# Second copies of routed rows replaced by one combined row per token, with the phases of a mixture of experts kept apart

## The diff under test

The second scatter of every group of rows is gone. Phase one now writes its total beside the row in the tile, and scatters both together (262 values) to the second expert's region in a DRAM tensor of its own, `second_rows`. Phase two loads these wide rows, after all scatters of phase one have landed, and has no carry loads. The pipelines of all engines drain at the end of phase one and start again. The normed rows get a buffer of their own, the ring of tiles has 12 places in place of 15, and results are weighted three tiles behind in place of four.

```diff
-BOTH = 20
+WIDE = ROW + D
-RING, RING_LOW = 15, 8
-YRING, YRING_OWN = 9, 5
-CLAG, CLAG2 = 5, 9
-LAGY = 4
+RING, RING_LOW = 12, 4
+LAG = 3
...
-    sums = nc.dram_tensor("first_sums", (XS_ROWS, D), F32, kind="Internal").ap()
+    xs2 = nc.dram_tensor("second_rows", (XS_ROWS, WIDE), F32, kind="Internal").ap()
...
             def load_tile(i):
...
-                sp.dma_start(xt[b][:, 0:n, :], xs[bass.ds(rows[i], n * P), :].rearrange("(p q) r -> p q r", q=n)
+                rows, wide = (xs, ROW) if i < PART else (xs2, WIDE)
+                sp.dma_start(xt[b][:, 0:n, 0:wide], rows[bass.ds(r, n * P), :].rearrange("(p q) r -> p q r", q=n)
                              ).then_inc(tile_in[b], 16)
...
                 if j == PART:
-                    sp.wait_ge(s["pads_done"], 16 * (2 + 3 * E))
+                    sp.wait_ge(s["pads_done"], 16 * (2 + K * E))
+                    for b in range(RING):
+                        sp.wait_ge(tile_out[b], scattered(max(range(b, PART, RING))))
+                load_tile(j)
...
-                if on(j, CLAG, PART):
-                    load_carry(j - CLAG)
-                if j == PART + CLAG2:
-                    wait_sums()
-                if on(j, PART + CLAG2, PART):
-                    load_carry(j - CLAG2)
...
             for g in range(G):
-                send_rows(g, 0)
-                if g < BOTH:
-                    send_rows(g, 1)
-            for g in range(BOTH, G):
-                send_rows(g, 1)
+                send_rows(g)
...
-                to, last, col = (sums, XS_ROWS - 1, SLOT2) if i < PART else (out_rows, TOK - 1, NUMBER)
+                to, last, col = (xs2, XS_ROWS - 1, SLOT2) if i < PART else (out_rows, TOK - 1, NUMBER)
+                first = 0 if i < PART else ROW
                 for q in range(quarters(i)):
                     pool.indirect_dma_start(
                         to, bass.IndirectOffsetOnAxis(ap=xt[b][:, q, col:col + 1].bitcast(I32), axis=0),
-                        ys[i % YRING][:, q, :], None, bounds_check=last, oob_is_err=False
+                        xt[b][:, q, first:WIDE], None, bounds_check=last, oob_is_err=False
                         ).then_inc(tile_out[b], 16)
...
# TensorE; ScalarE and VectorE alike
-            for j in range(1, SLOTS + LAGY):
-                if j == 1:
-                    up(0)
-                if on(j, 0, SLOTS):
-                    turn_x(j)
-                if j > 1 and on(j, 1, SLOTS):
-                    up(j - 1)
-                if on(j, LAGY, SLOTS):
-                    turn_y(j - LAGY)
-                if on(j, 2, SLOTS):
-                    down(j - 2)
+            def experts_on(first):
+
+                def there(i):
+                    return first <= i < first + PART
+
+                for j in range(first, first + PART + LAG):
+                    if j == first + 1:
+                        up(first, range(0, 2))
+                    if there(j) and j > 0:
+                        turn_x(j)
+                    if there(j - 1):
+                        up(j - 1, range(2, C) if j == first + 1 else range(C))
+                    if there(j - 3):
+                        turn_y(j - 3)
+                    if there(j - 2):
+                        down(j - 2)
+
+            experts_on(0)
+            experts_on(PART)
...
             def weigh_y(i):
...
                 ready(dve, "y_ps", i)
-                dve.wait_ge(carry_in[i % YRING], i // YRING * 16 + 16)
                 for q in range(n):
-                    y = ys[i % YRING][:, q, :]
-                    m = dve.scalar_tensor_tensor(out=y, in0=bank[7][:, q * P:(q + 1) * P], scalar=xt[b][:, q, gate:gate + 1],
-                                                 in1=y, op0=ALU.mult, op1=ALU.add)
+                    total = xt[b][:, q, ROW:WIDE]
+                    m = dve.scalar_tensor_tensor(out=total, in0=bank[7][:, q * P:(q + 1) * P], scalar=xt[b][:, q, gate:gate + 1],
+                                                 in1=xt[b][:, q, 0:D] if i < PART else total, op0=ALU.mult, op1=ALU.add)
```

More of the change, by code:

```diff
@@ L43 @@
 PHASE = E * STRIDE
-UNUSED = K * PHASE
+UNUSED = PHASE
 XS_ROWS = UNUSED + W
 SKIP = XS_ROWS
-BOTH = 20
+WIDE = ROW + D
 assert NA <= GA * N // W - (E - 1)
@@ L73, in build @@
 def build(nc, x, adj, Wm, a, Wg, bg, W1, b1, W2, b2, out):
-    xs = nc.dram_tensor("routed_rows", (XS_ROWS, ROW), F32, kind="Internal").ap()
-    sums = nc.dram_tensor("first_sums", (XS_ROWS, D), F32, kind="Internal").ap()
+    xs = nc.dram_tensor("first_rows", (XS_ROWS, ROW), F32, kind="Internal").ap()
+    xs2 = nc.dram_tensor("second_rows", (XS_ROWS, WIDE), F32, kind="Internal").ap()
     x_tiles = x.rearrange("g (t p) d -> p (g t) d", p=P)
@@ L88, in build @@
         weights_in = [ctx.enter_context(nc.semaphore(f"weights_in{i}")) for i in range(E)]
-        rows_sent = [ctx.enter_context(nc.semaphore(f"rows_sent{i}")) for i in range(3)]
+        rows_sent = [ctx.enter_context(nc.semaphore(f"rows_sent{i}")) for i in range(2)]
         tile_in = [ctx.enter_context(nc.semaphore(f"tile_in{i}")) for i in range(RING)]
@@ L93, in build @@
         w2_in = [ctx.enter_context(nc.semaphore(f"w2_in{i}")) for i in range(2)]
-        carry_in = [ctx.enter_context(nc.semaphore(f"carry_in{i}")) for i in range(YRING)]
         bank = [ctx.enter_context(nc.psum_tensor(f"bank{i}", [P, 512], F32)) for i in range(8)]
@@ L166, in build @@
         base_i = sb("base_i", [1, KE], I32)
-        pad_rows = sb("pad_rows", [P, ROW])
-        ys_own = sb("ys_own", [P, YRING_OWN, Q, D])
+        pad_rows = sb("pad_rows", [P, WIDE])
+        xn = sb("xn", [P, 2, Q, D])
         spare = Wstage[:].rearrange("p k n -> p (k n)")
@@ L182, in part @@
                 f"p ({' '.join(names)}) -> p {' '.join(names)}", **dict(zip(names, shape)))
-        xt_low = part(RING_LOW, Q, ROW)
+        xt_low = part(RING_LOW, Q, WIDE)
         g_sb = part(C, W)
-        yT = part(3, W)
+        yT = part(2, W)
         X_flat = X[:].rearrange("p n r -> p (n r)")
-        more_xt, more_ys = (RING - RING_LOW) * Q * ROW, (YRING - YRING_OWN) * Q * D
-        xt_high = X_flat[:, 0:more_xt].rearrange("p (b q r) -> p b q r", q=Q, r=ROW)
-        ys_more = X_flat[:, more_xt:more_xt + more_ys].rearrange("p (b q d) -> p b q d", q=Q, d=D)
+        xt_high = X_flat[:, 0:(RING - RING_LOW) * Q * WIDE].rearrange("p (b q r) -> p b q r", q=Q, r=WIDE)
         xt = [xt_low[:, b] for b in range(RING_LOW)] + [xt_high[:, b] for b in range(RING - RING_LOW)]
-        ys = [ys_own[:, b] for b in range(YRING_OWN)] + [ys_more[:, b] for b in range(YRING - YRING_OWN)]
         W1now = sb("W1now", [P, 2, 2, H], F32R)
@@ L329, in _ @@
             sp.wait_ge(s["consts_made"], 1)
-            blank = pad_rows[:].rearrange("p (o r) -> p o r", o=1).to_broadcast([P, Q, ROW])
-            none = pad_rows[:, 0:D].rearrange("p (o r) -> p o r", o=1)
+            blank = pad_rows[:].rearrange("p (o r) -> p o r", o=1).to_broadcast([P, Q, WIDE])
             for g in range(2, G):
                 if g == 8:
-                    sp.dma_start(xs[UNUSED:XS_ROWS, :].rearrange("(p q) r -> p q r", q=Q), blank).then_inc(s["pads_done"], 16)
-                    sp.dma_start(sums[UNUSED:XS_ROWS, :].rearrange("(p q) d -> p q d", q=Q),
-                                 none.to_broadcast([P, Q, D])).then_inc(s["pads_done"], 16)
+                    sp.dma_start(xs[UNUSED:XS_ROWS, :].rearrange("(p q) r -> p q r", q=Q), blank[:, :, 0:ROW]
+                                 ).then_inc(s["pads_done"], 16)
+                    sp.dma_start(xs2[UNUSED:XS_ROWS, :].rearrange("(p q) r -> p q r", q=Q), blank
+                                 ).then_inc(s["pads_done"], 16)
                 if g + AHEAD - 1 < G:
@@ L347, in close_region @@
                                      skip_runtime_bounds_check_because="a region has room for every token and these rows")
-                sp.dma_start(xs[bass.ds(end, n * P), :].rearrange("(p q) r -> p q r", q=n), blank[:, 0:n, :]
+                to, wide = (xs, ROW) if k == 0 else (xs2, WIDE)
+                sp.dma_start(to[bass.ds(end, n * P), :].rearrange("(p q) r -> p q r", q=n), blank[:, 0:n, 0:wide]
                              ).then_inc(s["pads_done"], 16)
-                if k == 1:
-                    sp.dma_start(sums[bass.ds(end, n * P), :].rearrange("(p q) r -> p q r", q=n),
-                                 none.to_broadcast([P, n, D])).then_inc(s["pads_done"], 16)
             sp.wait_ge(s["w1_lo"], E)
@@ L357, in _ @@
             sp.wait_ge(rows_sent[0], 16 * T * GA)
-            rows = {}
             def load_tile(i):
@@ L363, in load_tile @@
                 n = quarters(i)
-                rows[i] = nc.values_load(row_i[0:1, i:i + 1], engines=[sp.engine], min_val=0, max_val=XS_ROWS - W,
-                                         skip_runtime_bounds_check_because="made from whole tiles of the regions")
```

(120 more changed lines are left out.)

## The computation

```python
x = x + gnn(layernorm(x), adj, W, a)
# ffn, on layernorm(x), xf: 8192 x 128
top_w, top_i = jax.lax.top_k(xf @ Wg + bg, 2)
top_w = jax.nn.softmax(top_w, axis=-1)
w_dense = jnp.sum(one_hot(top_i, 8) * top_w[..., None], axis=1)
for e in range(8):
    h = gelu(xf @ W1[e] + b1[e])            # 128 -> 512, exact gelu
    out = out + w_dense[:, e:e + 1] * (h @ W2[e] + b2[e])   # 512 -> 128
x = x + out
```

## The kernel as it stood

| | us |
|---|---|
| median of 3 runs | 485.73 (484.91 to 489.38) |
| the profiled execution's own time | 483.77 |
| its span | 481.4 |
| TensorE (PE) busy | 409.5 |
| VectorE (DVE) busy | 380.1 |
| ScalarE (ACT) busy | 347.4 |
| GpSimd (POOL) busy | 340.4 |
| of which the 128 scatters of rows in the graph part and after it | 129.8 |

### Profiler output for the unedited kernel

One profiled execution on the slowest core, in us unless ns is written; L12 is line 12 of the kernel. 1 busy time (PEld: TensorE's weight loads), 2 busy tenths in 40 slices (PEclk: granted clock), 3 DMA queues, 4 the chain that ended last, 5 costly groups with the idle time before them and its releaser, 6 DMA issues.

```text
span 481.4 us, 10174 instructions
## 1 busy us (share of the span) xinstructions
PE 409.5 (85%) x2466; PEld 343.9 (71%) x2466; DVE 380.1 (79%) x1472; ACT 347.4 (72%) x779; POOL 340.4 (71%) x340
## 2 busy tenths in 40 slices
PE   1777899889989957799979999978999999999930
PEld 1566678778778845587758788977887888789930
DVE  4378989988988887979589788867869888888830
ACT  1487788888778845678868787778878887878710
POOL 3255577777777777777887777776447878777773
PEclk9999999999999995799999999999999999999995
DMA  8764245455443239896899999999479877867820
GB/s 237 229 175 112 67 121 142 134 147 145 135 121 97 80 115 317 198 301 238 264 347 359 361 354 324 344 314 371 173 244 374 306 276 243 305 235 294 307 74 1
DMA packets 74539, 108.09 MB, mean 225 GB/s; under 512 B 10073, under 2 KB 51347, under 8 KB 74480
## 3 DMA queue, kind: packets, MB, share of 16 engines
q1 hardware_dynamic: 47344, 39.90, 29.1%
q10 hardware_dynamic: 18048, 50.34, 27.5%
q0 software_dynamic: 9088, 17.20, 10.8%
HBM read 37.80 MB, written 23.19 MB: 127 GB/s over the span
## 4 chain that ended last, share of the span: by engine, by line
PE 35%; issue 6%; ACT 5%; DVE 5%; DMA 3%; ACTq 2%; POOL 2%; SPq 1%; POOLq 0%; DVEq 0%
PE bank L645 5%; PE bank L643 5%; PE bank L644 5%; PE bank L664 5%; PE bank L662 5%; PE bank L663 4%; PE bank L612 3%; ACT Wstage L817 3%; PE bank L651 2%; ACT X L764 2%; ACTq L291 1%; POOL out_dram L502 1%; DMA ys_own<-routed_rows 1%; ACT Wstage L764 1%; DVE gTl L1340 1%
## 5 line engine op out<-in xcount | busy, mean ns | idle before, releaser
L481 POOL DMA_INDIRECT routed_rows<-X,slot x128 | 129.8, 1014 | 39.8 <-issue 35.9
L817 ACT ACTIVATE Wstage<-bank,bT 128x512 f32<-128x512 f32 (+1 forms) x184 | 107.4, 625 | 10.9 <-DVE gTl L1340 7.5
L1340 DVE TENSOR_TENSOR gTl<-Wstage,gTh 128x1024 fp32r<-128x1024 f32 (+1 forms) x92 | 97.9, 1064 | 3.2
L643 PE MATMUL bank<-xTh,W1now 128*128 128x512 f32 (+1 forms) x184 | 71.7, 389 | 0.6 <-issue 0.6
L662 PE MATMUL bank<-gTh,W2now 128*128 128x512 f32 (+1 forms) x184 | 69.9, 380 | 1.9 <-ACT Wstage L824 1.5
L1338 DVE CAST gTh<-Wstage 128x1024 fp32r<-128x1024 f32 (+1 forms) x92 | 57.5, 625 | 16.7 <-ACT Wstage L817 16.4
L645 PE MATMUL bank<-xTh,W1now 128*128 128x512 f32 (+1 forms) x184 | 67.8, 369 | 0.0
L644 PE MATMUL bank<-xTl,W1now 128*128 128x512 f32 (+1 forms) x184 | 67.6, 367 | 0.0
L664 PE MATMUL bank<-gTh,W2now 128*128 128x512 f32 (+1 forms) x184 | 66.2, 360 | 0.0
L663 PE MATMUL bank<-gTl,W2now 128*128 128x512 f32 (+1 forms) x184 | 65.7, 357 | 0.0
L824 ACT ACTIVATE Wstage<-bank,bT 128x512 f32<-128x512 f32 (+1 forms) x46 | 28.7, 624 | 42.6 <-PE bank L664 31.2
(11 more groups left out here) (188 smaller groups left out, 982.0 us busy)
## 6 DMA issues: line engine op xcount, KB each, us to landing
W1now<-W1hl ACTq DMA_DIRECT2D x44, 512.0 KB
W2now<-W2hl ACTq DMA_DIRECT2D x44, 512.0 KB
adj_sb<-in_adj_dram SPq DMA_DIRECT2D x32, 256.0 KB
Wstage<-routed_rows SPq DMA_DIRECT2D x17, 268.0 KB, 4.7
Wstage<-in_L_ffn_W_dram ACTq DMA_DIRECT2D x16, 256.0 KB, 3.9
X<-routed_rows SPq DMA_DIRECT2D x15, 268.0 KB, 4.9
X<-in_x_dram SPq DMA_DIRECT2D x28, 128.0 KB
ys_own<-routed_rows SPq DMA_DIRECT2D x10, 256.0 KB
```

The costliest lines, as they stand in the source:

```text
L481: pool.indirect_dma_start(xs, bass.IndirectOffsetOnAxis(ap=slot[:, n, k:k + 1], axis=0), X[:, n, :], None).then_inc(rows_sent[2 if k else ...
L643: nc.tensor.matmul(U[c][:, 0:n], hi, xTh[:, b, 0:n], start=True, stop=False)
L817: nc.scalar.activation(g_sb[:, c, 0:n], U[c][:, 0:n], ACT.Gelu, bias=bT[:, bass.ds(e * C + c, 1)]).then_inc(s["gelu_done"], 1)
L1340: dve.tensor_tensor(gTl[:, b, c, 0:w], g_sb[:, c, 0:w], gTh[:, b, c, 0:w].bitcast(F32), ALU.subtract).then_inc(s["g_lo"], 1)
```

## Expected

The prediction took TensorE to bound the expert part. It summed 24.5 us added and 12 saved to about 12 us slower, forecasting 497.5 us with a range of 488 to 507.

## On the chip

Change in run time: +0.84%.

| | before | changed |
|---|---|---|
| median of 20 runs, us | 487.03 | 490.91 |
| lowest and highest | 484.19 to 489.38 | 488.44 to 495.59 |
| the profiled execution's own time | 483.77 | 492.36 |
| its span | 481.4 | 490.6 |

The changed kernel is slower by 0.84%: the ratio is 1.0084, with a 95% interval of 1.0061 to 1.0107, which is 4.1 us (3.0 to 5.2) of 487. The two profiled executions lie further apart than that, 8.6 us: the one of before is 3.3 us under its median, the changed one 1.5 us over its own. Two of the ten executions of one experiment (results weighted three tiles behind, alone) took 540.02 and 807.94 us, far from the other eight, and are left out of its ratio.

What follows compares the result with a forecast made beforehand.

Steps and rivals of the forecast that it cites:

- TensorE is the bound: Expert part of the kernel: TensorE nearly always busy, except a stall between 240 and 250 us and the end.
- a full drain and refill: Between the phases: all engines empty and restart on the critical path while TensorE idles.
- The drain: Between last down product of phase one and phase two: some 20 us added, plus 2 for scatters still queued.
- the landing: Between the phases: the last scatters take 5.5 us to land, with about 1 for issue and semaphores.
- the load: Between the phases: loading the wide tile back takes about 6 us, against 4.7 for 268 KB.
- The other parts: Between the phases: bias 0.5, transpose 0.4, weighting 0.6, two scatters 2.6, norm 1.6, transposes 0.7, high and low parts 1.3 us.
- The restart at a lower clock: Start of phase two: TensorE restarts slowly after idling, at a reduced granted clock; 2.5 us added.
- The stall behind the late copies: Between 240 and 250 us: first-phase loads wait for the second copies' scatters; removing them saves 3.1 us.
- 2 more beside the half tiles: At the half tiles: fewer transfers beside them save 2 us, a guess.
- The end: Closing queue of GpSimd scatters, last starting 9.5 us after the last VectorE weighting began: 7 us saved.
- The other half of the reason: Entry to phase two: GpSimd arrives without a backlog, part of the case for 7 us saved at the end.
- The rival that was named: Relieved GpSimd stops delaying attention and first tiles, drain only 15 us, time near 482 us; over 1% faster given 0.09.

## Review

### Why the direction was right and the size was not

The main cause of the measured 4.1 us is that phase two may load its tiles only when all scatters of phase one have landed: TensorE idles for 14.9 us in between and for some microseconds runs at the lower clock after it, while the rest of the change gives back all but 4 us of that. Two runs enclose it. With the 64 second scatters left out of the kernel before, and no drain, the kernel took 480.43 us, 1.1% or 5.3 us under the kernel before. With the drain alone put into it, it took 510.44 us, 4.75% over.

The changed kernel has both, and pays less for the drain than that: its gap is 14.9 us and not 20.7, since its last scatter begins 4.5 us behind the last product of phase one and not 10.8. By the timelines this difference comes from the lag of three tiles for four: put alone into the kernel before, it brought the last scatter of the whole kernel from 9.5 to 5.4 us behind the last weighting, while with the drain alone, lag four, GpSimd was as far behind at the end of the kernel, long after all second copies, as at the drain. That GpSimd's queue is not filled by other scatters counts as well: with the 64 scatters put back into the changed kernel as dead work that nothing waits for, the last scatter began 13.7 us behind, the gap was 24.0 us and the kernel took 504.34 us, 13.4 more. In the kernel before the same scatters had no such effect at the end of phase one, as the loads of its tiles waited for them, and GpSimd caught up meanwhile: it was 12 us behind the weighting at the first tile and 0.9 us at the last one of phase one.

The steps of the prediction, one by one:

- That TensorE is the bound and that a full drain and refill goes onto its path: right. Nothing hides it: but for one transposition of 0.44 us TensorE has no work between 328.3 and 340.6 us.
- The drain, about 20 us and 2 for scatters still queued: this is the step that failed. It measured 14.9 us. Two terms were mis-sized, the landing and the load. For the landing of the last scatter 5.5 us were taken and 1 for issue and semaphores; in the drain it is 1.7 from the scatter's end to the issue of the load. One of these microseconds was counted twice, as the 5.5 us run from the start of a scatter, and the scatters had a term of their own; from its start the last scatter landed after 2.1 us. For the load of a tile of 524 KB about 6 us were taken; it landed in 3.5. Both prices came from medians of loaded stretches. In phase one of the kernel before the DMA share is 0.9 to 1.06 over long stretches; in the changed kernel it is 0.03 from 333 to 335 us, while the last scatter lands. The other parts came out near: the chain from bias to weighting 1.75 us for 1.5, the last scatters with those still queued 3.7 for 4.6, and norm, transposes, high and low part 4.2 for 3.6.
- The restart at a lower clock, 2.5 us: right in kind and a little small. Phase two took 133.5 us in place of 129.9, and the granted clock was 0.73 in the 20 us from 340 on. The 3.6 us are not the clock alone: the refilling pipeline also left TensorE without work for 2.4 us from 348.6 on.
- The stall behind the late copies, 3.1 us saved, and 2 more beside the half tiles as a guess: 5.1 against the 6.4 us by which phase one got shorter. The copies' share was shown: without them phase one of the kernel before was 3.9 us shorter. The share of the loads that now come after the half tiles is only read from the traces: with the wait removed phase one took 4.5 us longer at a DMA share of 0.92 and 0.97.
- The end, 7 us saved: 5.5 measured. The reason that held is the lag of three tiles for four: alone in the kernel before it made the end 4.6 us shorter (14.9 in place of 19.5), though that kernel's total stayed the same, 487.52 us, with part of the gain lost earlier in it. The other half of the reason, that GpSimd no longer enters phase two with a backlog, did not hold, as there had been none: in phase two of both kernels the first scatter of a whole tile begins 0.9 to 1.8 us after the tile's last weighting, by the timeline, but for the last two or three whole tiles, where it is 2.2 to 5.0. And with the second scatters left out of the kernel before the end took 20.4 us, no less than with them.

With the measured terms the sum is 14.9 and 3.6 added, 6.4 and 5.5 saved: 6.6 us. The 20 runs say 3.0 to 5.2. The missing 2 us lie within what one execution differs from the next (the changed kernel's spread over 7 us), and no run tells more of them. The drain was priced 7 us too dear and the other terms missed by 1 to 1.5 us each, in both directions, so the direction held and the size, 12 us, did not.

The rival that was named, a relieved GpSimd that lets the graph part and the first tiles run sooner, had the drain right at 15 us and its gain wrong: TensorE's first up product came no sooner (188.3 against 185.7 to 189.4 us in kernels with all copies).

Taking away the wait alone gave back only 5.2 us of the changed kernel (485.70 us), although the gap fell from 14.9 to 4.3. Phase one took 4.5 us longer, most likely because the loads that are free to run earlier meet the weights of the half tiles, and phase two was no shorter (134.4 us for 133.5), as the clock fell after the short gap too.

### What to carry to other kernels

Price a drain from the state that the machine is in then: here the last scatter landed in 2.1 us where the median of a loaded stretch was 5.5, and the load behind it in 3.5 where about 6 had been taken, but the queue of the engine that issues the last transfers has to be added in full. A barrier turns every microsecond by which a side engine lags into idle time of the main one, so first ask how far behind it is when the barrier comes, and what makes it so: the gap was 14.9 us with the last scatter 4.5 us behind, 20.7 with 10.8 and 24.0 with 13.7. The lag of a software pipeline is part of that: at the end of the kernel a lag of four tiles made the drain 4.6 us longer than one of three. A gain found beside a barrier (here fewer scatters, worth 5.3 us) is worth trying without the barrier.

### What the hardware showed

The landing of one scatter of 128 rows had a median of 5.5 us in phase one of the kernel before; in the drain of the changed kernel, with rows twice as long, the scatter landed after 2.1 us and the dependent load was issued 2.7 us after the scatter began. The Trainium skill, page "DMA: Bandwidth & Descriptors", section "Anatomy of one DMA — SWDGE (gpsimd) path", gives 2.0 us and the bytes over 436e3 per us for a transfer issued by GpSimd; 128 rows of 1048 bytes make 2.3 us by it, an estimate. The drain agrees with that, the loaded stretch does not.

The landing goes with the load of the DMA engines in other stretches too. The scatters of results in the kernel before, four to eight of each stretch:

| stretch, us | DMA share | smallest, median and largest us to landing |
|---|---|---|
| 228 to 260 | 0.95 | 5.0, 5.6, 6.0 |
| 300 to 340 | 0.91 | 4.1, 4.4, 5.6 |
| 380 to 440 | 0.76 | 2.5, 2.8, 3.9 |

The loads show the same. DMA issues of the changed kernel (count, KB each, median us to landing):

```profile
X<-second_rows SPq DMA_DIRECT2D x9, 524.0 KB, 10.0
Wstage<-second_rows SPq DMA_DIRECT2D x7, 524.0 KB, 4.4
```

The first such load, alone in the drain, landed after 3.5 us; the median over the nine, most of them issued within 10 us behind it, is 10.0. Two later loads of this size, issued at 373.7 and 380.7 us, landed in 4.7 and 4.1.

After the 11.3 us without work the clock stayed at its lower level (0.50, 1.2 GHz) for several microseconds of products. Windows of the changed kernel:

```profile
340.00:344.00 4.00, 1.97 (x6) 1.48 (x7) 0.69 (x1) 2.69 (x7) 0.00 (x0) 0.50 0.97 363
344.00:348.00 4.00, 4.00 (x14) 3.18 (x14) 0.41 (x1) 1.97 (x3) 0.00 (x0) 0.57 1.00 353
348.00:351.00 3.00, 0.61 (x3) 0.17 (x1) 2.93 (x5) 2.91 (x6) 0.00 (x0) 0.97 1.03 421
351.00:355.00 4.00, 3.98 (x13) 3.38 (x14) 1.70 (x2) 1.60 (x3) 0.00 (x0) 0.59 1.03 420
355.00:365.00 10.00, 10.00 (x49) 8.19 (x49) 8.04 (x13) 8.70 (x17) 0.00 (x0) 1.00 0.79 314
```

It rose, and fell again after the refilling pipeline left TensorE without work at 348 to 351 us, so that a single gap was paid for twice. At the lower level products of 512 columns start 0.43 us apart (343.94, 344.37 and 344.79 in the chain of waits), at the full one 0.23 (331.78, 332.01 and 332.24 in the kernel before). The Trainium skill, page "TensorE: Matmul & The Clock Gate", section "Wait — 56ns, not 53.3ns?", has 426.7 and 215.7 ns for the same distance; the trace agrees with the first and is somewhat above the second.
